# SyncE's queue in an attention stage: store ahead of packing, fewer DMAs, a later remainder

### What is the reference?

```python
# x: (16, 256, 256)
xn = layernorm(x)
q, k, v = ((xn @ W + b).reshape(16, 256, 16, 16) for W, b in ((Wq, bq), (Wk, bk), (Wv, bv)))
scores = einsum('bnhd,bmhd->bnmh', q, k) / 4
att = softmax(scores, axis=2)                     # over the keys m
s = einsum('bnmh,bmhd->bnhd', att, v).reshape(16, 256, 256) + xn
g = silu(shared(xn) + routed_top1(xn))            # 8 experts, 256 -> 512 -> 256
out = x + s * g
```

### What does the change do?

On SyncE's queue a step stores q and k of unit w + 4 first and then packs unit w + 3; before, it was the other way round. Packing takes six DMAs for a unit: one for all 64 rows of `QP` in each half, read twice from the same source, two for `KP`. Before, they were eight, and `QP` got 48 rows (rows 48 to 63 beyond the two maximum rows are read by no product). The maximum rows go in two DMAs, each over both halves, in place of four. The store of the attention's result for a batch (`store_s`) comes at the start of the following odd step and waits for the same batch. On VectorE the step's first maximum comes ahead of the remainders. `OTs` has two buffers, and its copy on ScalarE waits for the transposes of one unit earlier.

```diff
--- before.py
+++ after.py
@@ -161,7 +161,7 @@
         RW = sb("RW", [P, KD, EC])
         bqk = sb("bqk", [P, 2, 2])
         bvb = sb("bvb", [P, D])
-        OTs = sb("OTs", [P, 2, N])
+        OTs = sb("OTs", [P, 2, 2, N])
         rden = sb("rden", [P, 16])
         sst = sb("sst", [P, 2, D])
         xr = sb("xr", [P, 2, D])
@@ -367,20 +367,19 @@
                 def place(t, half, r0, r1):
                     return t[s][HALF * half + r0:HALF * half + r1, :].bitcast(F32)
                 for half in range(2):
-                    sp.dma_start(place(QP, half, 0, 2 * DH), part(0, 0, 2, half)).then_inc(packed[s], 16)
-                    sp.dma_start(place(QP, half, 2 * DH, 3 * DH), part(0, 0, 1, half)).then_inc(packed[s], 16)
-                    sp.dma_start(place(KP, half, 0, DH), part(1, 0, 1, half)).then_inc(packed[s], 16)
-                    sp.dma_start(place(KP, half, DH, 3 * DH), part(1, 0, 2, half)).then_inc(packed[s], 16)
+                    for t, a in ((QP, 0), (KP, 1)):
+                        rows = part(a, 0, 2 - a, half)
+                        twice = rows.rearrange("(o r) c -> o r c", o=1).to_broadcast([2] + list(rows.shape))
+                        sp.dma_start(place(t, half, 0, (4 - 2 * a) * DH), twice).then_inc(packed[s], 16)
+                    sp.dma_start(place(KP, half, 2 * DH, 3 * DH), part(1, 1, 2, half)).then_inc(packed[s], 16)
 
             def max_rows(i, w):
                 s, _ = slot_use(i, w)
                 sp.wait_ge(m_hi, count(i, w, 1, 1))
                 sp.wait_ge(m_lo, count(i, w, 1, 1))
-                for half in range(2):
-                    for l in range(2):
-                        row = HALF * half + MROW + l
-                        sp.dma_start(QP[s][row:row + 1, :].bitcast(F32).rearrange("o (r q) -> o r q", q=P),
-                                     mm[8 * half:8 * half + 8, l, :].bitcast(F32)).then_inc(m_in[s], 16)
+                for l in range(2):
+                    sp.dma_start(QP[s][MROW + l:MROW + l + HALF + 1:HALF, :].bitcast(F32)
+                                 .rearrange("b (r q) -> b r q", q=P), mm[:, l, :].bitcast(F32)).then_inc(m_in[s], 16)
 
 
             store_xn(0)
@@ -411,10 +410,13 @@
             def step(i, w):
                 m, b = w % 2, i * 2 + w // 2
                 first = isinstance(i, int) and RING * i + w == 0
+                if m == 1 and not (isinstance(i, int) and RING * i + w == 1):
+                    sp.wait_ge(normed, count(i, w, 1, -1))
+                    store_s(b - 1)
+                if not first and exists(i, w, AHEAD - 1):
+                    store_qk(i, w + AHEAD - 1)
                 if exists(i, w, 3):
                     pack(i, w + 3)
-                if not first and exists(i, w, AHEAD - 1):
-                    store_qk(i, w + AHEAD - 1)
                 if exists(i, w, 1):
                     max_rows(i, w + 1)
                 if m == 0 and exists(i, w, 6):
@@ -422,9 +424,6 @@
                     if not (isinstance(i, int) and i == 0):
                         sp.wait_ge(xr_ready, b * 4 + 8)
                     rows(b + 3, (w // 2 + 1) % 2, xst, xst_in)
-                if m == 0 and not first:
-                    sp.wait_ge(normed, count(i, w, 1, 0))
-                    store_s(b - 1)
 
             def store_s(b):
                 sp.dma_start(s_d[bass.ds(b * N, N), :].rearrange("(j p) c -> p j c", p=P), sst[:, :, :])\
@@ -600,7 +599,7 @@
                     if w == 0 and loads:
 
                         s, use = slot_use(i, 1)
-                        pool.wait_ge(m_in[s], use * 64)
+                        pool.wait_ge(m_in[s], use * 32)
                         load_half(i, i, half_in)
                     if w == 1 and loads:
                         pool.wait_ge(half_in, i * 32 + 32)
@@ -703,7 +702,7 @@
                 act.wait_ge(mt_ready, count(i, w, 1, 1))
                 if not (isinstance(i, int) and RING * i + w == 0):
                     s, use = slot_use(i, w - 1) if w % RING else (RING - 1, i + w // RING)
-                    act.wait_ge(m_in[s], use * 64)
+                    act.wait_ge(m_in[s], use * 32)
                 a_.mul(mm[:, 0, :], ps[0:16, TRN, 0:P], -1.0).then_inc(m_hi, 1)
 
 
@@ -738,8 +737,8 @@
 
             def o_copy(i, w, gr):
                 act.wait_ge(pv_done, count(i, w, 2, gr + 1))
-                wait(act, ot_ready, count(i, w, 1, 0))
-                a_.activation(OTs[:, gr, :], ps[:, PV, gr * N:(gr + 1) * N], ACT.Copy).then_inc(o_copied, 1)
+                wait(act, ot_ready, count(i, w, 1, -1))
+                a_.activation(OTs[:, w % 2, gr, :], ps[:, PV, gr * N:(gr + 1) * N], ACT.Copy).then_inc(o_copied, 1)
 
             def step(i, w):
                 first = isinstance(i, int) and RING * i + w == 0
@@ -1056,11 +1055,11 @@
                 def ahead(c):
                     if exists(i, w, 2):
                         reduce_chunk(i, w + 2, c)
+                ahead(0)
                 if not first and exists(i, w, AHEAD - 1):
                     lo_parts(i, w + AHEAD - 1)
                 if exists(i, w, 1):
                     max_lo(i, w + 1)
-                ahead(0)
                 ahead(1)
                 ahead(2)
                 ahead(3)
@@ -1217,7 +1216,7 @@
                 j, pair = c // 4, c % 4 ^ 1
                 half, g = pair % 2, pair // 2
                 if c == 0:
-                    pe.wait_ge(packed[s], use * 128)
+                    pe.wait_ge(packed[s], use * 96)
                 wait(pe, s_reduced, count(i, w, SC, (-1, 0, -2)[c] if c < 3 else c - 2))
                 rows = slice(HALF * half, HALF * half + MROW)
 
@@ -1241,7 +1240,7 @@
                 s, use = slot_use(i, w)
                 gr, kt, half = c // 4, c // 2 % 2, c % 2
                 if c == 0:
-                    pe.wait_ge(m_in[s], use * 64)
+                    pe.wait_ge(m_in[s], use * 32)
                 wait(pe, exp_done, count(i, w, 8, c - 1))
                 rows = slice(HALF * half, HALF * half + MROW + 2)
 
@@ -1281,7 +1280,7 @@
                 for gr in range(2):
                     for j in range(2):
                         c = (2 * gr + j) * P
-                        ins = transpose(ps[:, TRN, c:c + P], OTs[:, gr, j * P:(j + 1) * P])
+                        ins = transpose(ps[:, TRN, c:c + P], OTs[:, w % 2, gr, j * P:(j + 1) * P])
                 ins.then_inc(ot_ready, 1)
```

### What did one profiled run look like?

The page is one execution under the profiler, slowest core; times in us unless marked ns, Lnnn a source line. Parts: engine busy times, 40 slices in busy tenths (PEclk is TensorE's granted clock), DMA queues, the critical chain, the costliest instruction groups (busy, mean ns, idle before and its releaser), DMA issues.

```text
span 773.1 us, 17968 instructions
## 1 busy us (share of the span) xinstructions
PE 671.0 (87%) x5438; PEld 544.2 (70%) x5439; DVE 431.7 (56%) x933; ACT 332.4 (43%) x693; POOL 295.3 (38%) x330
## 2 busy tenths in 40 slices
PE   1777699797988898989889999999999889889985
PEld 0546466565666665666448888888888888889984
DVE  6756878676687777787513444444444434334342
ACT  1342267565666666666643223333332323333331
POOL 6000155333333334320000647469000466656666
PEclk9675599899899999999859999999999999999998
DMA  9472586867677877776015433332111333334442
GB/s 282 149 227 76 140 225 201 208 173 203 181 200 190 210 191 212 191 200 175 17 34 165 135 132 133 115 132 78 54 54 35 116 123 128 115 110 132 126 137 82
DMA packets 85330, 111.91 MB, mean 145 GB/s; under 512 B 10960, under 2 KB 73296, under 8 KB 85296
## 3 DMA queue, kind: packets, MB, share of 16 engines
q1 hardware_dynamic: 78304, 89.57, 40.8%
q0 software_dynamic: 6992, 21.90, 9.0%
HBM read 71.31 MB, written 39.58 MB: 143 GB/s over the span
## 4 chain that ended last, share of the span: by engine, by line
PE 50%; SPq 13%; DMA 11%; issue 8%; DVE 8%; POOL 6%; ACT 3%; POOLq 0%; DVEq 0%; ACTq 0%
PE ps L1409 21%; PE ps L1156 7%; DMA QP<-mm 5%; PE ps L1250 4%; PE ps L1274 4%; PE ps L1436 4%; SPq L382 3%; DMA qk_d<-stag 3%; PE ps L1203 2%; PE ps L1500 2%; PE ps L1210 2%; DVE mx L986 2%; SPq L373 2%; SPq L371 2%; SPq L370 2%
## 5 line engine op out<-in xcount | busy, mean ns | idle before, releaser
L986 DVE TENSOR_REDUCE mx<-ps 128x2 f32<-128x512 f32 x256 | 163.1, 679 | 16.1 <-PE ps L1226 15.4
L1250 PE MATMUL ps<-QP,KP 50*128 50x256 f32 x512 | 106.9, 329 | 32.3 <-DMA QP<-mm 20.8
L1250 PEld LDWEIGHTS ps<-QP,KP 50*128 50x128 f32 x512 | 74.6, 201 | 69.5 <-issue 40.5
L1226 PE MATMUL ps<-KP,QP 48*128 48x256 f32 x512 | 105.9, 328 | 2.8 <-DVE mx L986 2.6
L1409 PE MATMUL ps<-WHI,xTf 128*128 x312 | 101.0, 406 | 0.6 <-ACT xTf L774 0.6
L1436 PE MATMUL ps<-xT,SHI 128*128 128x256 f32 x512 | 88.4, 285 | 0.9 <-ACT xT L795 0.8
L736 ACT ACTIVATE late<-ps 128x512 f32<-128x512 f32 x128 | 72.5, 591 | 29.4 <-PE ps L1250 29.0
L1226 PEld LDWEIGHTS ps<-KP,QP 48*128 48x128 f32 x512 | 73.8, 199 | 4.7 <-DVE mx L986 3.8
L1436 PEld LDWEIGHTS ps<-xT,SHI 128*128 128x128 f32 x512 | 73.7, 194 | 1.3 <-issue 1.0
L736 ACT ACTIVATE PT<-ps 128x512 f32<-128x512 f32 x128 | 69.7, 596 | 10.9 <-PE ps L1250 10.4
L1094 DVE TENSOR_TENSOR hTs<-ps,hTs 128x512 fp32r<-128x512 f32 x39 | 27.0, 692 | 79.8 <-ACT hTs L786 79.8
(11 more groups left out here) (164 smaller groups left out, 1368.5 us busy)
## 6 DMA issues: line engine op xcount, KB each, us to landing
qk_d<-stag SPq DMA_DIRECT2D x32, 512.0 KB, 3.7
QP<-qk_d SPq DMA_DIRECT2D x64, 128.0 KB
KP<-qk_d SPq DMA_DIRECT2D x64, 128.0 KB
WRAW<-in_wgu POOLq DMA_DIRECT2D x16, 512.0 KB, 5.1
xin<-xs_d SPq DMA_DIRECT2D x39, 128.0 KB, 2.1
ys_d<-yb SPq DMA_DIRECT2D x39, 128.0 KB, 1.7
x_all<-in_x SPq DMA_DIRECT2D x4, 1024.0 KB, 9.7
xn_d<-xnr SPq DMA_DIRECT2D x8, 512.0 KB, 3.0
```

Of the source, the lines that this page charges most:

```text
L986: v.reduce_max(mx[:, w % 2, at_h:at_h + 2, j], SA[c % 3], AX.X).then_inc(s_reduced, 1)
L1226: return mmul(SA[c % 3][:, h, :], QP[s][rows, col + j * P:col + (j + 1) * P], KP[s][rows, col:col + N], start=True, stop=True, tile_positi ...
L1250: return mmul(ps[:, ST + c % 2, h * N:(h + 1) * N], KP[s][rows, col + kt * P:col + (kt + 1) * P], QP[s][rows, col:col + N], start=True, st ...
```

### How fast was the old version?

| | before |
|---|---|
| median of 3 runs | 774.73 us (769.2 to 778.73) |
| the profiled execution | 774.72 us |
| its span in the profile | 773.1 us |
| TensorE matmul busy | 671.0 us, 87% |
| TensorE weight load busy | 544.2 us, 70% |
| VectorE busy | 431.7 us, 56% |
| ScalarE busy | 332.4 us, 43% |
| GpSimd busy | 295.3 us, 38% |
| moved by DMA | 111.91 MB, mean 145 GB/s |
| chain that ended last | TensorE 50%, SyncE's queue 13%, DMA 11%, issue 8%, VectorE 8% |

### Did it help?

The kernel now needs 54.6% more time.

The changed kernel takes 1196.76 us (median of 4 runs, 1189.92 to 1206.35), the kernel before 774.83 us (median of 4). The ratio is 1.546, 95% interval 1.531 to 1.561.

What follows compares the result with a forecast made beforehand. The prediction took the loop through SyncE's queue to bound the attention stage. It took 60% of the scores' 20.8 us wait for maximum rows, 12.5 us, off 774.7 us, giving 762 us, 8 in 10 between 738 and 790.

Steps and rivals of the forecast that it cites:

- the price of a packing DMA: On SyncE's queue: about 0.48 us for each packing DMA, so six take 2.86 us and two fewer save 0.95 us.
- The other side that the forecast named: Attention loop: heavier transfers and a beginning 2 us into the step add 0.8 us a step, 798 us; slower by over 2%: 0.23.
- later start: On SyncE's queue: remainders follow a maximum needing this step's first scores, so 1.97 us pass before the first issue.
- later landing: At the DMA engines: maximum rows stand behind store and 896 KB and land 1.5 to 2 us later.
- The gain of 12.5 us out of 20.8 us of waits: TensorE's transposed scores: 60% of their 20.8 us of waiting for the maximum rows goes, 12.5 us.
- a new loop of 9.7 us: Loop through SyncE's queue, one step: 9.7 us after the change, against 10.6 us in the chain step read.
- The forecast's terms: Loop through SyncE's queue: 1.97 us before first issue, 0.5 store, 2.86 six packings, 0.7 and 3.65 maximum DMAs with landing.
- the wait that the change removed: SyncE's packing waits for the store issued the step before, 21.4 us in 200 us; a full step to land removes it.

### Why was the prediction wrong?

The forecast was 762 us, a gain of 12.5 us; the change takes 1196.76 against 774.83 us. The main cause is the packing (SyncE's reads of q and k from DRAM into the rows that the score products take), where one DMA now reads its source twice. With different rows in place of the repeated ones, the same bytes, DMAs and order, the kernel took 809.4 us; with the old eight packing DMAs, 805.3; with the new packing alone in the kernel before, 1139.7 against 770.6. So 370 to 390 of the 422 us belong to it.

**The step that failed is the price of a packing DMA.** The forecast gave each of the six the time that each of the eight had taken, 0.48 us on SyncE's queue, and added 128 KB for the two copies. Already the issues took more: six took 5.8 us (301.30 to 307.13) in one step and 4.2 (324.63 to 328.82) in the next, where 2.9 were counted. With different rows in place of the repeated ones six took 3.5 us, hardly less than the 3.8 of the eight before, so merging them saved 0.3 us a step and not 0.95. But the main point is how many DMA engines carry a transfer. The sources had been rows, 16 or 32 outermost; now a repeat of 2 stands outermost, and 768 of a unit's 896 KB pass through 2 of 16 engines. The trace shows it: from 316 to 320 us no compute engine runs, the DMA share is 0.13 = 2/16, at 51 GB/s, and two packets are under way at a time. 768 KB at that rate are 15.4 us. The maximum rows (the two rows of `QP` with the negated maxima, which the transposed scores need) are issued behind them and landed 13.2 us after their last issue began, where it was 3.65 in the step read before and the forecast had allowed 2 us more at the worst. So a step took 22.9 us in the mean, where it had taken 9.7.

The Trainium skill states this limit in "DMA: Bandwidth & Descriptors", in the section "Rules for kernel authors": the number of engines is set by the slowest dimension of the access patterns that isn't 1, and "a leading zero-stride broadcast of c copies — confines the whole DMA to at most c engines". The trace agrees, with 0.13 of the engines busy.

**The other side that the forecast named** was 798 us, by a loop that starts 2 us later in each step and by heavier transfers. It can't have made the result: different rows in place of the repeated ones leave order, start and bytes as they are and give 387 us back. But it comes near what the rest of the change does. With the old packing put back and all else changed the kernel took 805.3 us, 5.7% slower than before (4.7 to 6.7), so a gain would not have come without the repeat either. Its later start was there, 2.06 us in the step read; its later landing was not, with 2.3 to 3.4 us in three steps read, against 3.65 before.

**The gain of 12.5 us out of 20.8 us of waits** for the maximum rows rested on a new loop of 9.7 us against a step of 10.6 us read from the chain. That step was slower than the mean of 9.7 us, so against the mean even the sum gave nothing. With the old packing put back and all else changed a step takes 11.0 us in the mean (31 steps from 83.9 to 425.0 us). One step of that run: first scores to the end of the remainders (VectorE's part of q and k, which the store needs) 2.06 us, store to first packing 0.77 us from 262.61, eight packings 3.98 us, maximum rows and landing 2.88 us, next scores: 10.26 us. The forecast's terms, with eight packings, give 10.6 us, so they were about right for a step. What the sum left out is a second wait: the forecast let TensorE wait for the maximum rows alone, but the packing, now behind the store, must have landed too. In that run TensorE waited 18.7 us for the packing, for which it had not waited before, and still 22.7 for the maximum rows, against 20.8. SyncE in turn waited 68.6 us of 200 for the remainders, against 21.4 us for a store in the kernel before: the wait that the change removed had been smaller than the one that it made.

**The parts, as the runs separate them**, each with the old packing: two maximum DMAs in place of four are a gain of some 15 us (a ratio of 1.057 to the kernel before against 1.077), near 0.5 us a step, where the forecast had counted 1.4 us. VectorE's first maximum ahead of the remainders costs some 15 us (1.057 against 1.037). Both are uncertain by some 10 us. With both the old packing and VectorE's old order the kernel is still 3.7% slower than before (2.7 to 4.7), some 28 us, in spite of the gain of the maximum rows. What is left is the store ahead of packing, the moved store of the result and the second output buffer. That the store holds the packing up is the likely reason: in that kernel SyncE waits 48.7 us of 200 for the remainders before it can store, and TensorE waits 21.3 us over the run for the packing, while its wait for the maximum rows has fallen to 10.0. It was argued from that trace and not tried alone, so how much of the 28 us it makes stays open.

### What carries over to other kernels?

Two DMAs merged into one by a repeated source aren't the same transfer issued once: look at what stands outermost in each access pattern, and keep rows there. With 16, 32 or 64 rows outermost the kernel took 805 to 809 us; with a repeat of 2 it took 1197. For the two maximum DMAs of 8 KB an outermost 2 did no harm that the runs show. When a profile shows a small constant DMA share while everything waits, multiply it by 16: 0.13 is two engines. On an in-order queue, what is issued first imposes its wait on all behind it; a store moved ahead takes the packing along into its own dependence. And a new loop is to be held against the mean step, 9.7 us here, and not against one step of the chain, 10.6.

### What did the runs show of the hardware?

The repeated packing also held up SyncE. Its two maximum DMAs of 8 KB took 4.69 us to issue in the changed kernel at 328.92 us, 1.21 us with different rows in place of the repeated ones, and 1.10 us with the old packing (rows of the timeline: start us, us, what). In the steps where they took less, 1.4 to 1.8 us, the last packing DMA ahead of them took 2.0 to 3.0 us. First the changed kernel:

```profile
328.92 4.69 SPq L381 DMA_DIRECT2D QP<-mm  x2
```

Then different rows in place of the repeated ones:

```profile
253.57 1.21 SPq L381 DMA_DIRECT2D QP<-mm  x2
```

Then the old packing:

```profile
267.36 1.10 SPq L380 DMA_DIRECT2D QP<-mm  x2
```

And TensorE's clock fell in the pause of each step shown. Its work ended at 310.4 us and began again at 321.4. Granted 0.99 from 308 to 312 us, the clock was 0.50, the lower level of 1.2 GHz, from 316 to 320 us, and still from 320 to 324 us, with TensorE back at work. In the same way the work from 300.5 to 308 us, without a pause, went by at 0.50. Over the run a matmul of the transposed scores took 387 ns in the mean, against 329 before.
